# Flamingo block on one core: P·V with V's high and low halves side by side, and the halves added on VectorE

## The chip, the cores and the metric

One core of a Trainium2 chip runs the whole program. The metric is the device time in microseconds (us) of one execution; lower is better. TensorE (PE) multiplies, VectorE (DVE) and ScalarE (ACT) read PSUM and write SBUF, GpSimd (POOL) works on SBUF only, and SyncE (SP) issues most DMAs.

## The reference

64 sequences ("batches") of 128 tokens with 256 features pass through gated cross attention with 16 heads of 16, then through a mixture of 16 experts, each of which picks 64 tokens of every batch. The kernel treats the 64 batches as 8 groups of 8. Cut to what the change touches:

```python
attn = jnp.einsum('bhqd,bhkd->bhqk', q, k) * scale
attn_w = jax.nn.softmax(attn, axis=-1)
out = jnp.einsum('bhqk,bhkd->bhqd', attn_w, v)     # P.V, one head: 128x128 times 128x16
out = out.transpose(0, 2, 1, 3).reshape(B, S, D)
out = jnp.einsum('bsd,ed->bse', out, Wo) + bo
```

## The kernel before

Every fp32 operand of a matmul is split into an fp16 high half (HI) and an fp16 remainder (LO), and a product is three matmuls accumulated in PSUM: HI·HI, HI·LO, LO·HI (`three_pass`, L40). For P·V the stationary operand is the turned probabilities `PT` of one head (128x128) and the moving one is `V` of that head: 16 columns and a 17th that is 1 in the high half and 0 in the low half, so that column 17 of the result is the softmax's denominator. The 16 heads of a batch lie side by side in one PSUM bank, `small`, as `att_ps`, 17 columns each. `V` has three slots (batch n uses n % 3), with all high halves ahead of all low halves. DVE's `divide` takes the reciprocal of the 16 denominators into `den` (L1424), and `att_out` multiplies `att_ps` by it into `att` (L1430).

The program has two parts. In the first (batches up to 15, about the first 200 us) attention runs alone. In the second, 128 units of expert work follow each other, four slots f each; two units make a step t of eight slots s = 0 to 7, and a step carries one batch of attention along with it (steps 16 to 64; after that only expert work is left). A slot of PE is: `up_gate` (six 512-column matmuls into G_ps), an attention piece, `up_value` (six into V_ps), another attention piece, `down` (twelve 256-column matmuls into Y_ps) and `gather` (two matmuls). At the first slot of a unit `select` (L993) comes behind `up_gate`. The order on each engine is the order in which the code is written; engines meet at semaphores alone.

P·V is done in four chunks of four heads, c = 0 to 3 (`weigh_v`, L822). From batch 24 on (`by_dma`), the probabilities are turned by SP's DMA and not by PE; for these batches chunks 0 and 1 of batch t stand in slots 5 and 7 of step t, and chunks 2 and 3 in slots 1 and 3 of step t + 1. The PSUM bank `banks[1]`, into which PE turned the probabilities of earlier batches, is unused from then on.

Around it on DVE, slot 3 of step t is: `add_att`, `gate` (L1568, reads G_ps), `minima` (L1374), `gated` (L1575, reads V_ps and so frees it). Slot 4 is: `bias_qk` (L1468), which waits for POOL's `rotate_sin` (L626) to have read the old `qk`; `weighted` (L1553, empties Y_ps, for which PE's `select` waits); `p_low` (L1380, two operands in SBUF); `slots_of` (L1561, reads what `select` wrote); `divide` and `att_out` of batch t - 1; `gate`, for which PE's next `up_gate` waits; `h_stats` (L1447); `gated`. POOL's slot 4 is `add_rows` (L699, a DMA that POOL issues) and `rotate_sum` (L635). Once in each group of eight steps a step also carries the first pieces of the routing (L1489 to L1498), and the step behind it the last.

`H` is a ring of 24 slots for the normalised batches, from which `gather` picks tokens; POOL's `split_h` (L595) waits until the gathers of the batch that it overwrites are done.

Of the kernel before, what the change touches and what calls it, by code (L numbers as in the profile page):

```python
# [13 lines left out]
P = 128  # L14
HEADS = 16
# [8 lines left out]

ATT_UP = 16.0
SEL = 6
RING = 24
START = 16
FIRST = -5
HI, LO = 0, 1  # L30
# [2 lines left out]
def need(engine, semaphore, value):  # L33

    if isinstance(value, int) and value <= 0:
        return
    engine.wait_ge(semaphore, value)  # L37
# [12 lines left out]
def flamingo_kernel(nc, io):  # L50
# [14 lines left out]
    with ctx:  # L65
        def sb(name, shape, dt=F32):
            return ctx.enter_context(nc.sbuf_tensor(name, shape, dt))
# [4 lines left out]
        def sem(name):  # L72
            return ctx.enter_context(nc.semaphore(name))
# [52 lines left out]
        KS = sb("KS", [P, 2, PAIRS * P + 64], F16)  # L126
        QT = sb("QT", [P, 2, PAIRS, P], F16)
        KT = sb("KT", [P, 2, 2, PAIRS, P], F16)
        V = sb("V", [P, 3, 2, HEADS, HD + 1], F16)
        mn = sb("mn", [P, 2, 4])  # L130
        Pr = sb("Pr", [P, 2, 4, P])
        PT = sb("PT", [P, 2, 2, 4, P], F16)
        den = sb("den", [P, HEADS])
        att = sb("att", [P, HEADS, HD])
        att16 = sb("att16", [P, 2, D], F16)
        attT = sb("attT", [P, 2, K, P], F16)
        x1 = sb("x1", [P, 2, D])
# [50 lines left out]
        G_ps, V_ps, Y_ps, X_ps = banks[4:8]  # L188
        first_banks = [X_ps, Y_ps, V_ps, G_ps]
        att_ps = small[:, 0:HEADS * (HD + 1)].rearrange("p (h d) -> p h d", d=HD + 1)  # L190
        sel = Y_ps[:, D:D + TILES * 2 * SEL].rearrange("p (t b c) -> p t b c", t=TILES, b=2)

        def S_bank(n, c):
# [7 lines left out]
        def by_dma(n):  # L201

            return n >= DMA_FROM
# [14 lines left out]
        def v_cols(n):  # L218
            return vo_bank[:, 0:D] if n - 2 < START else M_ps[:, 0:D]
# [71 lines left out]
        s_pv = sem("pv")  # L291
        s_recip_den = sem("recip_den")
        s_att_sb = sem("att_sb")
        s_o_done = sem("o_done")
        s_x1_done = sem("x1_done")
        s_x1_out = sem("x1_out")
# [262 lines left out]
        def _(pool):  # L559
            pool.memset(QS[:, :, :, :], 0.0).then_inc(s_zero_set, 1)  # L560
            pool.memset(KS[:, :, :], 0.0).then_inc(s_zero_set, 1)
            pool.memset(sixteen[:, :], ATT_UP).then_inc(s_zero_set, 1)
            pool.memset(V[:, :, HI, :, HD:HD + 1], 1.0).then_inc(s_v_ones, 1)
            pool.memset(V[:, :, LO, :, HD:HD + 1], 0.0).then_inc(s_v_ones, 1)
            pool.memset(eps[:, :], LN_EPS).then_inc(s_zero_set, 1)
            pool.memset(minus_half[:, :], -0.5).then_inc(s_zero_set, 1)
            pool.memset(zeros[:, :], 0.0).then_inc(s_tk_free, 1)
# [27 lines left out]
            def split_h(n):  # L595
                if has(n):
                    pool.wait_ge(s_h_sb, n + 1)
                    if n >= RING:
                        pool.wait_ge(s_x_ps, 16 * (4 * (n // GB - 3) + 3) + 2 * (n % GB) + 2)
                    pool.tensor_copy(H[:, n % RING, HI, :], h32[:, :]).then_inc(s_h_hi, 1)  # L600
                    pool.wait_ge(s_h_hi, n + 1)
                    pool.tensor_tensor(H[:, n % RING, LO, :], h32[:, :], H[:, n % RING, HI, :],
                                       ALU.subtract).then_inc(s_h_lo, 1)
# [148 lines left out]
        def _(pe):  # L752

            pe.wait_ge(s_ident_in, 16)
            for w in range(4):
# [3 lines left out]
                        mm = pe.transpose(banks[w][:, (k * K + c) * P:(k * K + c + 1) * P],  # L759
                                          w_raw[:, w, c, k * P:(k + 1) * P], ident[:, :])  # L760
                mm.then_inc(s_wT_ps, 1)
            pe.wait_ge(s_v_ones, 2)
            pe.wait_ge(s_zero_set, 5)
            pe.wait_ge(s_wT_lo, 4)

# [56 lines left out]
            def weigh_v(n, c):  # L822
                if not has(n):
                    return
                g = 4 * n + c
                if c == 0:
                    pe.wait_ge(s_v_lo, n + 1)
                    need(pe, s_att_sb, n)
                if by_dma(n):
                    pe.wait_ge(s_pT_in, 16 * (turned(n, c) + 1))  # L830
                else:
                    pe.wait_ge(s_p_lo, g + 1)
                for hh in range(4):
                    h = 2 * (4 * (c // 2) + hh) + c % 2
                    mm = three_pass(pe, att_ps[:, h, :], lambda a, k: PT[:, c % 2, a, hh, :],
                                    lambda b, k: V[:, n % 3, b, h, :], [0])
                mm.then_inc(s_pv, 1)

            def turn_x(n):
# [280 lines left out]
        def _(act):  # L1120
# [1 line left out]
                return act.activation(out, in_, ACT.Copy, scale=scale)  # L1122

            act.wait_ge(s_zero_set, 5)
            act.wait_ge(s_v_ones, 2)

            def weights(m, u):
                act.wait_ge(w_in[m], 16 * (u + 1))
# [82 lines left out]
            def v_high(n):  # L1211
                if has(n):
                    act.wait_ge(s_v_done_ps, n + 1)
                    if n - 2 < START:
                        need(act, s_x1_done, min(n - 2, START - 2))
                    need(act, s_pv, 4 * (n - 2))
                    high(V[:, n % 3, HI, :, 0:HD], v_cols(n).rearrange("p (h d) -> p h d", d=HD),
                         1.0 / W_UP).then_inc(s_v_hi, 1)

            def tk_exp(g):  # L1220
# [138 lines left out]
        def _(dve):  # L1359
# [61 lines left out]
            def divide(n):  # L1421
                if has(n):
                    dve.wait_ge(s_pv, 4 * (n + 1))
                    dve.reciprocal(den[:, :], att_ps[:, :, HD]).then_inc(s_recip_den, 1)  # L1424

            def att_out(n):
                if has(n):
                    dve.wait_ge(s_recip_den, n + 1)
                    need(dve, s_att_lo, n)
                    dve.scalar_tensor_tensor(out=att[:, :, :], in0=att_ps[:, :, 0:HD], scalar=ATT_UP,  # L1430
                                             in1=den[:, :].unsqueeze(2).broadcast_to([P, HEADS, HD]),
                                             op0=ALU.mult, op1=ALU.mult).then_inc(s_att_sb, 1)

# [45 lines left out]
            def v_low(n):  # L1479
                if has(n):  # L1480
                    dve.wait_ge(s_v_hi, n + 1)
                    low(V[:, n % 3, LO, :, 0:HD], v_cols(n).rearrange("p (h d) -> p h d", d=HD),
                        V[:, n % 3, HI, :, 0:HD], 1.0 / W_UP).then_inc(s_v_lo, 1)

            def routing(g, piece):

# [168 lines left out]
            for u in range(UNITS):  # L1655
                q, i, t = u // QE, u % QE, START + u // 2
                for f in range(FC):
                    s = 4 * (u % 2) + f
                    g, k = routed(t)
                    if s == 4:  # L1660
                        bias_qk(t + 3)
                    if previous(u, f)[0] >= 1:
                        weighted(previous(u, f)[0] - 1, previous(u, f)[1])
                    if s == 0:
                        p_low(t - 1, 3 if by_dma(t - 1) else 2)
                    if s == 4:
                        p_low(t, 1 if by_dma(t) else 0)
                    if f == 0 and u:
                        slots_of(u - 1)
                    if s == 1:  # L1670
                        if not x_by_dma(t + 3):
                            x_low(t + 3)
                        x_stats(t + 5)
                    if s == 2:
                        if not by_dma(t - 1):
                            p_low(t - 1, 3)
                        if by_dma(t):
                            p_low(t, 0)
                        x_moments(t + 5)
                    if s == 3:  # L1680
                        add_att(t - 2)
                    if s == (4 if by_dma(t - 1) else 3):
                        divide(t - 1)
                        att_out(t - 1)
                    if s == 5:
                        logits(t - 4)
                        h_moments(t - 2)
                    if s == 6:
                        p_low(t, 2 if by_dma(t) else 1)
                    if s == 7 and x_by_dma(t + 4):  # L1690
                        x_low(t + 4)
                    if s == 2 and g is not None and k == 0:
                        routing(g, 0)

                    gate(u, f)
                    if f == 0 and i == 0 and q + 1 < NQ:
                        picks(q + 1, 0)
                    if s == 0:
                        route_gate(t - 4)
                    if s == 4:  # L1700
                        h_stats(t - 2)
                    if g is not None:
                        for piece in PIECES[k][s]:
                            if piece:
                                routing(g, piece)
                    if s == 1:
                        minima(t, 1)
                    if s == 3:
                        minima(t, 2)
                    if s == 5:  # L1710
                        minima(t, 3)
                    if s == 7:
                        v_low(t + 2)
                        minima(t + 1, 0)
                        norm_h(t - 2)
                    gated(u, f)
                    if f == 2 and i + 1 < QE and q + 1 < NQ:
                        picks(q + 1, i + 1)
                    if f == 0 and u < E:
                        weights(2, u)  # L1720
                    if f in (1, 2) and u + 1 < E:
                        weights(f - 1, u + 1)
# [55 lines left out]
```

## Time and profile before

| | us |
|---|---|
| median of 3 runs | 2668.23 (2666.47 to 2668.77) |
| profiled execution, its own time | 2667.05 |
| its span, first to last instruction | 2665.2 |
| PE busy | 2572.2 (97%) |
| POOL busy | 2081.5 (78%) |
| DVE busy | 1925.6 (72%) |
| ACT busy | 1569.2 (59%) |

PE is busy for 97% of the span, and the rest of its time lies mostly in the first part. Since matmuls overlap, busy time doesn't tell what one of them costs in a row of many: that is read as the distance between starts. The last P·V matmul starts at 2130.5 us.

### The profile page before, as it was taken

To read this page: it belongs to the slowest core of one execution; us is meant where nothing else is said; L and a number is where in the kernel's file an instruction comes from. 1 tells how busy PE (TensorE), PEld (TensorE's weight loads), DVE (VectorE), ACT (ScalarE), POOL (GpSimd) and SP (SyncE) were. 2 spreads that over 40 slices of the span, in tenths; PEclk is the share of its full clock that TensorE was granted. 3 is DMA by queue.
4 is the path that set the end of the run, shared out by engine and by line. 5 is a ranking of instruction groups with operands and counts; after the bars stand their busy time and mean duration, and the time that the engine had idled before them with its cause. 6 is when DMAs were issued, how large, how long until landed. Compare 5 with 4: busy or idle time off the path is not lost. (4 is left out here: it accounts for less than half of the span.)

```text
span 2665.2 us, 61102 instructions
## 1 busy us (share of the span) xinstructions
PE 2572.2 (97%) x20640; PEld 1708.7 (64%) x20640; DVE 1925.6 (72%) x3665; ACT 1569.2 (59%) x3646; POOL 2081.5 (78%) x1994
## 2 busy tenths in 40 slices
PE   6888999999999999999999999999999999999997
PEld 4775666666666666666666666666666666666664
DVE  5887889777886877777787787878777655555543
ACT  5887676665665666566656656656665544444442
POOL 5776887878888888888888888888878776666666
PEclk8999999999999999999999999999999999999999
DMA  5876888879989989988987998899898755555554
GB/s 138 164 151 162 207 223 201 210 155 182 194 169 185 183 175 196 174 185 181 197 178 165 200 180 183 181 180 193 171 194 168 166 133 127 126 128 127 127 129 89
DMA packets 665651, 451.63 MB, mean 169 GB/s; under 512 B 499456, under 2 KB 608000, under 8 KB 665344
## 3 DMA queue, kind: packets, MB, share of 16 engines
q1 hardware_dynamic: 591616, 380.59, 56.8%
q0 software_dynamic: 73728, 67.14, 21.9%
q8 instruction: 169, 2.77, 0.4%
q14 instruction: 138, 1.13, 0.1%
HBM read 228.43 MB, written 100.66 MB: 123 GB/s over the span
## 5 line engine op out<-in xcount | busy, mean ns | idle before, releaser
L45 PE MATMUL bank<-X,W 128*128 128x512 f16 x6144 | 1458.4, 380 | 2.0 <-ACT X L1122 1.5
L699 POOL DMA_INDIRECT out_dram<-Y,slot_row x512 | 820.9, 1603 | 199.9 <-DVE Y L1553 115.9
L45 PEld LDWEIGHTS bank<-X,W 128*128 128x128 f16 x6144 | 582.8, 98 | 545.4 <-issue 2.2
L688 POOL TENSOR_TENSOR U<-sg,U 128x512 f16<-128x512 f32 x512 | 654.5, 1278 | 292.0 <-ACT U L1122 291.1
L45 PE MATMUL bank<-W,U 128*128 128x256 f16 x6144 | 757.5, 273 | 2.4 <-DVE Y L1553 1.7
L45 PEld LDWEIGHTS bank<-W,U 128*128 128x128 f16 x6144 | 590.4, 98 | 106.1 <-DVE Y L1553 2.6
L1122 ACT ACTIVATE U<-sg 128x512 f16<-128x512 f32 x512 | 323.9, 633 | 532.1 <-DVE sg L1575 529.2
L1568 DVE SCALAR_TENSOR_TENSOR sg<-sg,bank 128x512 f32<-128x512 f32 x512 | 350.9, 685 | 367.4 <-ACT sg L1256 364.2
L1256 ACT ACTIVATE sg<-bank 128x512 f32<-128x512 f32 x512 | 305.5, 597 | 296.7 <-PE bank L45 278.6
L1122 ACT ACTIVATE X<-bank 128x512 f16<-128x512 f32 (+1 forms) x513 | 302.0, 594 | 173.4 <-PE bank L952 161.8
L1575 DVE SCALAR_TENSOR_TENSOR sg<-bank,sg 128x512 f32<-128x512 f32 x512 | 349.9, 683 | 19.7 <-DVE sg L1568 0.9
L1553 DVE TENSOR_SCALAR Y<-bank,slots 128x256 f32<-128x256 f32 x512 | 245.1, 479 | 161.3 <-PE bank L45 159.2
L1150 ACT ACTIVATE Pr<-bank,mn 128x128 f32<-128x128 f32 x1024 | 291.3, 376 | 4.6 <-DVE mn L1374 4.5
L952 PE MATMUL bank<-pick,H 128*128 128x256 f16 x1024 | 195.0, 273 | 2.8 <-DVE pick L1542 1.4
L1542 DVE TENSOR_TENSOR pick<-POS,iota 128x512 f16<-128x512 f16 x128 | 179.4, 1404 | 0.0
L1374 DVE TENSOR_REDUCE mn<-bank 128x4 f32<-128x512 f32 x256 | 174.2, 680 | 1.1 <-PE bank L808 1.0
L45 PE MATMUL bank<-WT,xT 128*128 128x256 f16 x1152 | 155.3, 283 | 13.0 <-DVE xT L1418 6.4
L1380 DVE TENSOR_TENSOR w_raw<-Pr,w_raw 128x512 f16<-128x512 f32 x160 | 164.3, 1027 | 0.0
L45 PEld LDWEIGHTS bank<-V,PT 128*128 128x128 f16 x3072 | 111.9, 96 | 69.5 <-DVE PT L1385 26.5
L45 PEld LDWEIGHTS bank<-WT,xT 128*128 128x128 f16 x1152 | 109.9, 100 | 41.0 <-ACT r_z L1139 11.9
L45 PE MATMUL bank<-V,PT 128*128 128x17 f16 x3072 | 116.4, 172 | 19.1 <-DVE PT L1385 18.6
L626 POOL TENSOR_TENSOR rot_b<-qk,rope 128x256 f32<-128x256 f32 x128 | 115.4, 1120 | 0.0
(129 smaller groups left out, 2634.5 us busy)
## 6 DMA issues: line engine op xcount, KB each, us to landing
W<-w_split SPq DMA_DIRECT2D x336, 512.0 KB, 6.1
w_raw<-in_w_dram SPq DMA_DIRECT2D x48, 512.0 KB, 5.0
w_split<-W SPq DMA_DIRECT2D x48, 512.0 KB, 3.5
x_in<-in_x_dram SPq DMA_DIRECT2D x64, 128.0 KB, 4.0
c_in<-in_ctx_dram SPq DMA_DIRECT2D x64, 128.0 KB
x_res<-in_x_dram SPq DMA_DIRECT2D x64, 128.0 KB
out_dram<-x SPq DMA_DIRECT2D x64, 128.0 KB
out_dram<-Y,slot_row POOLq DMA_INDIRECT x512
```

The lines of the kernel that those rows point to most:

```text
L45: mm = eng.matmul(out, stationary(a, k), moving(b, k), start=(first and n == 0), stop=(last and n == len(todo) - 1), skip_group_check=True)
L688: pool.tensor_tensor(U[:, u % 2, LO, f, :], sg[:, f % 2, :], U[:, u % 2, HI, f, :], ALU.subtract).then_inc(s_u_lo, 1)
L699: pool.indirect_dma_start(out=out_rows, out_offset=bass.IndirectOffsetOnAxis(ap=slot_row[:, u % 2, t:t + 1], axis=0), in_=Y[:, t, :], in_o ...
L952: mm = pe.matmul(dst[:, 256 * k:256 * (k + 1)], H[:, n % RING, half, k * P:(k + 1) * P], pick[:, q % 2, b // 2, :, b % 2, :], start=True, ...
L1122: return act.activation(out, in_, ACT.Copy, scale=scale)
L1150: a = act.activation(Pr[:, c % 2, h, :], S_bank(n, c)[:, h * P:(h + 1) * P], ACT.Exp, bias=mn[:, c % 2, h:h + 1], scale=-1.0)
L1256: act.activation(sg[:, f % 2, :], G_ps[:, :], ACT.Tanh, scale=0.5 / W_UP).then_inc(s_th_done, 1)
L1374: dve.tensor_reduce(mn[:, c % 2, :], S_bank(n, c)[:, :].rearrange("p (h k) -> p h k", h=4), AX_X, ALU.min).then_inc(s_min_done, 1)
L1542: dve.tensor_tensor(pick[:, q % 2, b2, :, :, :], pos.rearrange("p b i -> p i b").unsqueeze(3).broadcast_to([P, QE, 2, TOP]), iota[:, :].un ...
L1553: dve.tensor_scalar(Y[:, t, :], Y_ps[:, 0:D], slots[:, u % 2, t, 0:1], None, ALU.mult).then_inc(s_y_sb, 1)
L1568: dve.scalar_tensor_tensor(out=sg[:, f % 2, :], in0=sg[:, f % 2, :], scalar=1.0, in1=G_ps[:, :], op0=ALU.add, op1=ALU.mult).then_inc(s_gat ...
L1575: dve.scalar_tensor_tensor(out=sg[:, f % 2, :], in0=V_ps[:, :], scalar=0.5 / (W_UP * W_UP), in1=sg[:, f % 2, :], op0=ALU.mult, op1=ALU.mul ...
```

## The change

For the batches whose probabilities are turned by DMA (24 to 63), a head's V is now one row of 33 columns: 16 high, a 1, 16 low. One matmul with the high half of the probabilities multiplies all 33, a second with the low half multiplies the first 17 and is accumulated onto them. High·high + low·high and the denominator stand in columns 0 to 16, high·low in columns 17 to 32. 16 heads of 33 columns don't fit one bank, so heads 0 to 7 go to `small` and heads 8 to 15 to `banks[1]`. Two matmuls a head take the place of three. DVE now copies columns 17 to 32 of each bank to the new buffer `att_sum`, adds columns 0 to 15, and multiplies the sum, which is in SBUF, by `den`. `divide` moves from slot 4 to the end of slot 3, behind `gated`; `att_out` stays in slot 4. For batches 0 to 23 there are three matmuls as before, the second with 16 columns where it had 17. One memset of V takes the place of two, and the ring H has 22 slots where it had 24, with the wait rewritten for this size.

```diff
-RING = 24
+RING = 22
-        V = sb("V", [P, 3, 2, HEADS, HD + 1], F16)
+        V = sb("V", [P, 3, HEADS, 2 * HD + 1], F16)
+        att_sum = sb("att_sum", [P, HEADS, HD])
+        VW, HH = 2 * HD + 1, HEADS // 2
+        att_half = [b[:, 0:HH * VW].rearrange("p (h d) -> p h d", d=VW) for b in (small, banks[1])]
...
-                        pool.wait_ge(s_x_ps, 16 * (4 * (n // GB - 3) + 3) + 2 * (n % GB) + 2)
+                        pool.wait_ge(s_x_ps, 16 * (4 * ((n - RING) // GB) + 3) + 2 * ((n - RING) % GB) + 2)
...
+                if (n, c) == (DMA_FROM, 2):
+                    pe.wait_ge(s_p_lo, 4 * DMA_FROM)
...
-                    mm = three_pass(pe, att_ps[:, h, :], lambda a, k: PT[:, c % 2, a, hh, :],
-                                    lambda b, k: V[:, n % 3, b, h, :], [0])
+                    hi, lo, v = PT[:, c % 2, HI, hh, :], PT[:, c % 2, LO, hh, :], V[:, n % 3, h, :]
+                    if by_dma(n):
+                        out = att_half[c // 2][:, h % HH, :]
+                        pe.matmul(out, hi, v, start=True, stop=False, skip_group_check=True)
+                    else:
+                        out = att_ps[:, h, :]
+                        pe.matmul(out, hi, v[:, 0:HD + 1], start=True, stop=False, skip_group_check=True)
+                        pe.matmul(out[:, 0:HD], hi, v[:, HD + 1:VW], start=False, stop=False,
+                                  skip_group_check=True)
+                    mm = pe.matmul(out[:, 0:HD + 1], lo, v[:, 0:HD + 1], start=False, stop=True,
+                                   skip_group_check=True)
...
             def divide(n):
                 if has(n):
                     dve.wait_ge(s_pv, 4 * (n + 1))
-                    dve.reciprocal(den[:, :], att_ps[:, :, HD]).then_inc(s_recip_den, 1)
+                    if by_dma(n):
+                        need(dve, s_att_sb, n)
+                        for b in range(2):
+                            dve.reciprocal(den[:, HH * b:HH * (b + 1)], att_half[b][:, :, HD])
+                            a = dve.tensor_copy(att_sum[:, HH * b:HH * (b + 1), :], att_half[b][:, :, HD + 1:VW])
+                        a.then_inc(s_recip_den, 1)
+                    else:
+                        dve.reciprocal(den[:, :], att_ps[:, :, HD]).then_inc(s_recip_den, 1)
...
                     dve.wait_ge(s_recip_den, n + 1)
+                    if by_dma(n):
+                        for b in range(2):
+                            a = dve.tensor_tensor(att_sum[:, HH * b:HH * (b + 1), :], att_half[b][:, :, 0:HD],
+                                                  att_sum[:, HH * b:HH * (b + 1), :], ALU.add)
+                        a.then_inc(s_att_part, 1)
+                        dve.wait_ge(s_att_part, n - DMA_FROM + 1)
                     need(dve, s_att_lo, n)
-                    dve.scalar_tensor_tensor(out=att[:, :, :], in0=att_ps[:, :, 0:HD], scalar=ATT_UP,
+                    whole = att_sum[:, :, :] if by_dma(n) else att_ps[:, :, 0:HD]
+                    dve.scalar_tensor_tensor(out=att[:, :, :], in0=whole, scalar=ATT_UP,
...
-                    if s == (4 if by_dma(t - 1) else 3):
+                    if s == 3 and not by_dma(t - 1):
                         divide(t - 1)
+                        att_out(t - 1)
+                    if s == 4 and by_dma(t - 1):
                         att_out(t - 1)
...
                     gated(u, f)
+                    if s == 3 and by_dma(t - 1):
+                        divide(t - 1)
```

On PE, slot 3 of a step whose batch is turned by DMA (`bank5` is V_ps, `WT4,xT` the projection of q and k). Before:

```order
L808 MATMUL bank0<-KT,QT 128x128 x4
L45 MATMUL bank5<-X,W2 128x512 x6
L45 MATMUL bank2<-V,PT 128x17 x12
L45 MATMUL bank3<-WT4,xT 128x256 x12
L45 MATMUL bank6<-W3,U 128x256 x12
```

And of the changed kernel, where the pair shown stands once for each of the four heads:

```order
L811 MATMUL bank0<-KT,QT 128x128 x4
L45 MATMUL bank5<-X,W2 128x512 x6
L843 MATMUL bank1<-V,PT 128x33
L849 MATMUL bank1<-V,PT 128x17
...
L45 MATMUL bank3<-WT4,xT 128x256 x12
L45 MATMUL bank6<-W3,U 128x256 x12
```

Eight matmuls stand where twelve stood, and nothing else changes place on PE.

On DVE, from slot 3's last instructions to slot 4's `gate` in the same step (`bank4` is G_ps, `bank6` Y_ps, `w1_raw` the buffer of the split probabilities). Before:

```order
L1374 TENSOR_REDUCE mn<-bank0 128x4
L1575 SCALAR_TENSOR_TENSOR sg<-bank5,sg 128x512
L1468 SCALAR_TENSOR_TENSOR qk<-bank3,bqk 128x512
L1553 TENSOR_SCALAR Y<-bank6,slots 128x256
L1380 TENSOR_TENSOR w1_raw<-Pr,w1_raw 128x512
L1561 TENSOR_REDUCE slots<-bank6 64x8 x2
L1424 RECIPROCAL den<-bank2 128x16
L1430 SCALAR_TENSOR_TENSOR att<-bank2,den 128x256
L1568 SCALAR_TENSOR_TENSOR sg<-sg,bank4 128x512
```

And of the changed kernel:

```order
L1603 SCALAR_TENSOR_TENSOR sg<-bank5,sg 128x512
L1441 RECIPROCAL den<-bank2 128x8
L1442 COPY att_sum<-bank2 128x128
L1441 RECIPROCAL den<-bank1 128x8
L1442 COPY att_sum<-bank1 128x128
L1496 SCALAR_TENSOR_TENSOR qk<-bank3,bqk 128x512
L1581 TENSOR_SCALAR Y<-bank6,slots 128x256
L1394 TENSOR_TENSOR w1_raw<-Pr,w1_raw 128x512
L1589 TENSOR_REDUCE slots<-bank6 64x8 x2
L1452 TENSOR_TENSOR att_sum<-bank2,att_sum 128x128
L1452 TENSOR_TENSOR att_sum<-bank1,att_sum 128x128
L1458 SCALAR_TENSOR_TENSOR att<-att_sum,den 128x256
```

Four instructions stand ahead of `bias_qk` in the place of one reciprocal behind `slots_of`, two adds stand ahead of the multiplication, and both tensor operands of the multiplication (L1458) are now in SBUF.

## Rows read from the trace of the kernel before

**Rows 1.** The page: busy times, and PE's granted clock in 40 slices (tenths).
```profile
PE 2572.2 (97%) x20640; PEld 1708.7 (64%) x20640; DVE 1925.6 (72%) x3665; ACT 1569.2 (59%) x3646; POOL 2081.5 (78%) x1994
...
PEclk8999999999999999999999999999999999999999
```

**Rows 2.** Busy time by stretch: PE, weight loads, DVE, ACT, POOL, granted clock, DMA.
```profile
1100.00:1400.00 300.00, 297.14 (x2422) 196.19 (x2420) 235.25 (x429) 181.32 (x433) 251.00 (x241) 1.00 0.90 182
```

**Rows 3.** PE's waits, 800 to 1100 us: total, times, longest.
```profile
PE bank L993 <- DVE Y L1553: 2.4, 3, 1.9
```

**Rows 4.** Timeline of PE, ordinary step: start, duration, instruction, count.
```profile
1202.56 0.39 PE L808 MATMUL bank<-KT,QT 128*128 128x128 f16 x4
1202.78 1.46 PE L45 MATMUL bank<-X,W 128*128 128x512 f16 x6
1204.08 0.45 PE L45 MATMUL bank<-V,PT 128*128 128x17 f16 x12
1204.39 1.47 PE L45 MATMUL bank<-WT,xT 128*128 128x256 f16 x12
...
1208.52 0.25 PE L993 MATMUL bank<-AUX,pick 128*128 128x12 bf16 x4
...
1211.55 1.46 PE L45 MATMUL bank<-X,W 128*128 128x512 f16 x6
```

**Rows 5.** Tile PT: durations in ns (min/median/max) of what writes or reads it.
```profile
L486 SPq DMA_TRANSPOSE PT<-w_raw x160: 1233/1246/3141, 574.4 to 2115.4; - x160
```

**Rows 6.** Timeline of DVE, same step, slots 3 and 4.
```profile
1207.16 0.69 DVE L1468 SCALAR_TENSOR_TENSOR qk<-bank,bqk 128x512 f32<-128x512 f32 x1 [1.75 <-POOL rot_b L626]
1207.77 0.47 DVE L1553 TENSOR_SCALAR Y<-bank,slots 128x256 f32<-128x256 f32 x1
...
1209.20 0.26 DVE L1424 RECIPROCAL den<-bank 128x16 f32<-128x16 f32 x1
1209.50 0.43 DVE L1430 SCALAR_TENSOR_TENSOR att<-bank,den 128x256 f32<-128x256 f32 x1
1209.84 0.68 DVE L1568 SCALAR_TENSOR_TENSOR sg<-sg,bank 128x512 f32<-128x512 f32 x1
```

**Rows 7.** Timeline of DVE, last routing step: idle ahead of `bias_qk`, a 128-element operation.
```profile
1089.40 0.69 DVE L1468 SCALAR_TENSOR_TENSOR qk<-bank,bqk 128x512 f32<-128x512 f32 x1 [1.17 <-POOL rot_b L626]
...
1102.03 0.28 DVE L1534 TENSOR_TENSOR t_pos<-t_cum,t_msk 128x128 f32<-128x128 f32 x1
```

**Rows 8.** Timeline of POOL, the ordinary step's slot 4.
```profile
1209.07 1.58 POOL L699 DMA_INDIRECT out_dram<-Y,slot_row  x1 [0.90 <-DVE Y L1553]
1210.09 1.85 POOL L635 TENSOR_TENSOR rot_a<-rot_a,rot_b 128x512 f32<-128x512 f32 x1
```

**Rows 9.** Timeline of all engines, first routing step, slot 4.
```profile
1051.80 0.37 DVE L1561 TENSOR_REDUCE slots<-bank 64x8 f32<-64x24 f32 x2 [0.48 <-PE bank L993]
...
1052.20 0.26 DVE L1424 RECIPROCAL den<-bank 128x16 f32<-128x16 f32 x1
...
1052.57 1.87 POOL L635 TENSOR_TENSOR rot_a<-rot_a,rot_b 128x512 f32<-128x512 f32 x1
...
1052.83 0.68 DVE L1568 SCALAR_TENSOR_TENSOR sg<-sg,bank 128x512 f32<-128x512 f32 x1
...
1054.51 1.46 PE L45 MATMUL bank<-X,W 128*128 128x512 f16 x6
```

**Rows 10.** Timelines of DVE, then POOL: `picks` and what POOL runs beside it.
```profile
1081.82 3.23 DVE L1542 TENSOR_TENSOR pick<-POS,iota 128x512 f16<-128x512 f16 x1
...
1081.55 1.84 POOL L619 TENSOR_TENSOR rot_a<-qk,rope 128x512 f32<-128x512 f32 x1
1082.78 1.72 POOL L688 TENSOR_TENSOR U<-sg,U 128x512 f16<-128x512 f32 x1
```

**Rows 11.** Lines L1380 and L1430, 600 to 2100 us: durations in ns, min/median/max.
```profile
L1380 DVE TENSOR_TENSOR w_raw<-Pr,w_raw x155: 674/770/2186, 602.3 to 2096.7; 128x512 f16<-128x512 f32 x155
...
L1430 DVE SCALAR_TENSOR_TENSOR att<-bank,den x39: 424/424/426, 623.9 to 2098.7; 128x256 f32<-128x256 f32 x39
```

More of the change, by code:

```diff
@@ L293, in flamingo_kernel @@
         s_att_sb = sem("att_sb")
+        s_att_part = sem("att_part")
         s_o_done = sem("o_done")
@@ L562, in _ @@
             pool.memset(sixteen[:, :], ATT_UP).then_inc(s_zero_set, 1)
-            pool.memset(V[:, :, HI, :, HD:HD + 1], 1.0).then_inc(s_v_ones, 1)
-            pool.memset(V[:, :, LO, :, HD:HD + 1], 0.0).then_inc(s_v_ones, 1)
+            pool.memset(V[:, :, :, HD:HD + 1], 1.0).then_inc(s_v_ones, 1)
             pool.memset(eps[:, :], LN_EPS).then_inc(s_zero_set, 1)
@@ L761, in _ @@
                 mm.then_inc(s_wT_ps, 1)
-            pe.wait_ge(s_v_ones, 2)
+            pe.wait_ge(s_v_ones, 1)
             pe.wait_ge(s_zero_set, 5)
@@ L1124, in _ @@
             act.wait_ge(s_zero_set, 5)
-            act.wait_ge(s_v_ones, 2)
+            act.wait_ge(s_v_ones, 1)
             def weights(m, u):
@@ L1216, in v_high @@
                     need(act, s_pv, 4 * (n - 2))
-                    high(V[:, n % 3, HI, :, 0:HD], v_cols(n).rearrange("p (h d) -> p h d", d=HD),
+                    high(V[:, n % 3, :, 0:HD], v_cols(n).rearrange("p (h d) -> p h d", d=HD),
                          1.0 / W_UP).then_inc(s_v_hi, 1)
@@ L1481, in v_low @@
                     dve.wait_ge(s_v_hi, n + 1)
-                    low(V[:, n % 3, LO, :, 0:HD], v_cols(n).rearrange("p (h d) -> p h d", d=HD),
-                        V[:, n % 3, HI, :, 0:HD], 1.0 / W_UP).then_inc(s_v_lo, 1)
+                    low(V[:, n % 3, :, HD + 1:VW], v_cols(n).rearrange("p (h d) -> p h d", d=HD),
+                        V[:, n % 3, :, 0:HD], 1.0 / W_UP).then_inc(s_v_lo, 1)
             def routing(g, piece):
```

## The prediction

> **What bounds the kernel now.** I read the page's busy times first, then a table of busy time by stretch, then PE's waits, and last the timelines of PE, DVE and POOL around one P·V. The page has PE busy for 97% of the span, at a granted clock that reads 9 or more tenths nearly everywhere, its upper level of 2.4 GHz [rows 1]. Between 1100 and 1400 us PE is busy 297.14 of 300 us, DVE 235.25, POOL 251.00 and ACT 181.32 [rows 2]. The others have room on the average, so the price of PE's work sets the time as long as nobody is late for PE. PE's waits in such a stretch are few: three at `select` (L993) for DVE's `weighted`, 2.4 us together, the longest 1.9 [rows 3]. They recur in each group of eight steps around the routing. So there are two questions: what does a removed matmul give back, and does the longer work on DVE make it late for PE?
>
> **PE: what goes.** The trace has 160 turned chunks [rows 5], 40 batches of four. Each chunk loses four matmuls of twelve with their weight loads: 640 in all. Their mean duration says little, as they overlap; starts tell. The twelve P·V matmuls of a chunk start at 1204.08 and the next block starts at 1204.39: 0.31 us, 26 ns for each [rows 4]. The four matmuls of `select` with 12 columns take 0.14 us up to the next block, not less for each than those with 17, so at this width columns don't set the price. Four with 128 columns (L808) take 0.22, 55 ns each [rows 4]. Removing 640 at 26 ns gives 16.6 us.
>
> The matmul that stays gets 33 columns where it had 17, and no row shows 33. From below its price is that of 17 columns, 26 ns (a wider one can't be expected to be cheaper); from above it is that of 128 columns, 55 ns, which would cost 640 x 29 ns = 18.6 us and eat the whole gain. I take 26 ns, since 12 columns are no cheaper than 17 and 33 is far nearer to them than to 128; a straight line between 17 and 128 columns would give 30 ns, 2.7 us back. The Trainium skill (TensorE: Matmul & The Clock Gate, "Back-to-back issue gap") has one price for every width of 1 to 64 columns; by it the 33 columns cost nothing and the sum stays 16.6.
>
> The batches before 24 keep three matmuls; one column fewer is worth nothing at 26 ns. The new wait for `s_p_lo` is passed once, long after its event. With 22 slots in H, `split_h(n)` in step n + 3 needs the gathers of batch n - 22, which the code issues at least four steps before; with 24 there was more room, and neither waits. The memset is at the start, beside the first loads. All nothing.
>
> **DVE, slot 3.** Four instructions now stand between `gated` and `bias_qk`: twice a reciprocal of 8 and a copy of 128 elements out of PSUM. The reciprocal of 16 takes 0.26 us, an operation on 128 elements 0.28 [rows 6, 7], and in a queue each next one starts some 0.08 before the last ends (1207.16 + 0.69 against 1207.77, [rows 6]). Two at about 0.13 and two at 0.20 make 0.65 us; bounds are 0.4 (all at the price of the smallest) and 1.1 (none overlaps). P·V's matmuls have all started by 1204.39 [rows 4], and `gated` ends at 1205.41, 1.75 ahead of `bias_qk` [rows 6], so they don't wait. Behind them is an idle time of 1.75 us in an ordinary step, in which DVE waits for POOL's `rotate_sin`, and of 1.17 in the routing steps [rows 6, 7]. Both cover it: nothing. Without the cover, `weighted` and `select` would be late at once, since `weighted` ends at 1208.24 and `select` starts at 1208.52 [rows 4, 6].
>
> **DVE, slot 4.** The reciprocal goes (0.30 from its start to the next), and two adds of 128 elements with one operand in PSUM come, 0.21 + 0.29, and 0.04 for the wait on their own semaphore. Net +0.25 us ahead of `gate`; bounds +0.1 and +0.5. Behind it are queued `gate`, `h_stats`, `gated`. `gate` ends at 1210.52 and PE's next `up_gate` starts at 1211.55 [rows 4, 6]: 1.0 us of room. Covered in an ordinary step. Each P·V that is shorter by 0.1 us takes 0.1 of such room, which is also there.
>
> **The multiplication moves to SBUF.** L1430 reads one operand from PSUM and takes 424 to 426 ns in all 39 records. L1380, with two operands in SBUF, takes 674 to 2186 [rows 11], and `picks`, also with both in SBUF, is stretched to 3.23 us while POOL runs L619 and L688: it ends 0.55 after the second of these [rows 10]. So a DVE instruction with two SBUF operands that starts behind a POOL operation is held until POOL is through. The changed multiplication joins this kind. The Trainium skill (SBUF — State Buffer, "SBUF: two separate sides") states this as an exclusive lock on a port pair that VectorE shares with GpSimd: who starts first has it for the whole instruction. The trace agrees, with the 3.23 us.
>
> Who is first in slot 4? In an ordinary step the reciprocal starts 1.43 us after `weighted` [rows 6]. In its place the adds start; with 0.21, 0.29 and 0.04 the multiplication starts at +1.97. POOL's `rotate_sum` (L635) starts at 1210.09, +2.32 [rows 8]. It comes first by 0.35 us and isn't held. In the first routing step, though, DVE waits 0.48 for `select`, and the reciprocal starts at 1052.20, 0.37 ahead of `rotate_sum` at 1052.57 [rows 9]. The adds take 0.54, so the multiplication comes 0.17 too late, or 0.07 with `select` 0.1 earlier. It is then held to the end of L635 (1054.44) and ends 0.3 behind that, and `gate` starts about 1.8 us later than now. Its room to PE's `up_gate` (1053.51 to 1054.51) is 1.0, so PE waits 0.9. There is one such step in each group, five for batches 24 to 63: 4.5 us lost. Bounds: 0 and 5 x 1.8 = 9.
>
> **Waits that take part of the gain.** At the three waits of [rows 3] PE is held by a chain of POOL, `bias_qk` and `weighted`. PE work saved ahead of such a wait lengthens it. One chunk, 0.1 us, lies between the start of that chain and the wait: 3 x 0.1 x 5 = 1.5 us. For small losses elsewhere in the routing steps I take 0.5; the bounds of both are 0 and 4.
>
> **Sum.** -16.6 + 4.5 + 1.5 + 0.5 = -10.1 us. The profiled execution took 2667.05 (span 2665.2 and 1.85 around it), so it would take 2657; the median of the three runs is 1.2 above it. From 2668.2 this gives **2658 us**.
>
> **Rivals.**
>
> *The multiplication is first in the routing steps too.* The 0.07 to 0.17 us by which I have it late are as small as my errors on the adds. Then the 4.5 us aren't lost: 2668 - 14.6 = 2654 us.
>
> *The gain doesn't arrive.* Either 33 columns cost up to 55 ns, or DVE's queue, 0.25 later behind slot 4, meets POOL elsewhere in a worse way: L1380's median of 770 and maximum of 2186 ns show how much such meetings are worth [rows 11]. Against it: room on both sides of most waits is 0.3 to 2 us. With the whole of the 2.7 us or more of width and some 6 of new holds this is 2666 us.
>
> *Slower: the multiplication is held in every step.* It decides at +2.32: if the adds, the wait between them and the multiplication, or a later `slots_of` bring it 0.35 us later than I reckon, `rotate_sum` is first in the ordinary step too. It would be held until +4.17 and `gate` would start at about +4.4 where it is at +2.07 [rows 6, 8]. Less 1.0 of room, PE waits 1.35 us in each of 35 more steps, 47 us: 2658 + 47 = 2705 us. For it speaks how near the two starts are, against it that every term is read from a row of about the same size.
>
> **How the numbers follow.** Forecast 2658 (2655 to 2662): 0.53. First in the routing steps too, 2654: 0.2. Gain doesn't arrive, around 2666: 0.16. Held everywhere, 2705: 0.11. About 0.2%, 5.3 us, is what a measurement of this kernel can tell from no change, so 2662.9 to 2673.6 is "same". Faster: 0.53 + 0.2 and a little of the third, 0.74. Same: 0.15. Slower: 0.11. The range holds the first three cases: from 2651 (no hold and no lengthened waits, 16.6 off) to 2667. Held everywhere is left out, with 0.11, and what lies beyond the edges.
>
> **What would show it.** In the profile of the changed kernel, eight P·V matmuls take 0.21 us from start to start of the next block (0.31 before); more means that width costs. PE has 640 matmuls fewer. The four instructions of `divide` end before POOL's `rotate_sin` does, and the idle time ahead of `bias_qk` falls to about 1.1 in an ordinary step, 0.5 in a routing step. The multiplication takes 0.4 us in ordinary steps and about 2 in five routing steps, where PE waits for `gate`. If it takes 2 us everywhere, the slower rival is right. If it never does and PE still waits more than before, the loss is at another meeting of DVE and POOL. I would be wrong in the sum, too, if the waits for `select` grew by more than 0.1 each.

## The result and the profile after

| | before | after |
|---|---|---|
| median, us | 2668.5 (2666.47 to 2669.66, 4 runs) | 2728.23 (2726.46 to 2729.72, 4 runs) |
| profiled execution, us | 2667.05 | 2729.72 |
| its span, us | 2665.2 | 2727.7 |

The ratio is 1.022, with an interval of 1.0207 to 1.0233. The change makes the kernel slower by 60 us, where 2658 was forecast: outside the range, and on the other side.

The first look goes to PE, as in [rows 1]. From the page of the changed kernel:

```profile
PE 2565.9 (94%) x20000; PEld 1685.6 (62%) x20000; DVE 1980.9 (73%) x3865; ACT 1567.5 (57%) x3646; POOL 2097.9 (77%) x1993
...
PEclk8899999999999999999999999999999999999999
```

The 640 matmuls are gone, the granted clock is where it was (0.986 in the mean, 0.989 before), and PE's share fell from 97% to 94%: PE has less to do and stands idle more. Who keeps it waiting is in the table of PE's waits, 620 to 2250 us (the waiting group and its releaser, total us, times, longest); the largest groups are shown. Before:

```profile
PE bank L993 <- DVE Y L1553: 9.1, 10, 1.9
```

After:

```profile
PE bank L45 <- DVE sg L1596: 44.0, 32, 1.6
PE bank L1007 <- DVE Y L1581: 20.7, 35, 3.0
```

Two new waits stand there: `up_gate` for DVE's `gate` (L1596), 32 times some 1.4 us, and `select` (L1007) for `weighted` (L1581) in nearly every step where it was one step in four. The first is that of the slower rival. The timeline of an ordinary step of the changed kernel, in the place of [rows 4, 6, 8], shows how it arises (start, duration, instruction; in brackets the idle time ahead of it and its releaser):

```profile
1234.07 0.69 DVE L1496 SCALAR_TENSOR_TENSOR qk<-bank,bqk 128x512 f32<-128x512 f32 x1 [1.22 <-POOL rot_b L629]
1234.68 0.48 DVE L1581 TENSOR_SCALAR Y<-bank,slots 128x256 f32<-128x256 f32 x1
...
1235.41 0.24 PE L1007 MATMUL bank<-AUX,pick 128*128 128x12 bf16 x4 [0.45 <-DVE Y L1581]
...
1235.98 1.58 POOL L702 DMA_INDIRECT out_dram<-Y,slot_row  x1 [0.90 <-DVE Y L1581]
1236.10 0.49 DVE L1452 TENSOR_TENSOR att_sum<-bank,att_sum 128x128 f32<-128x128 f32 x2
...
1236.62 2.53 DVE L1458 SCALAR_TENSOR_TENSOR att<-att_sum,den 128x256 f32<-128x256 f32 x1
...
1237.01 1.85 POOL L638 TENSOR_TENSOR rot_a<-rot_a,rot_b 128x512 f32<-128x512 f32 x1
...
1239.07 0.68 DVE L1596 SCALAR_TENSOR_TENSOR sg<-sg,bank 128x512 f32<-128x512 f32 x1
...
1239.81 1.47 PE L45 MATMUL bank<-X,W 128*128 128x512 f16 x6 [1.21 <-DVE sg L1596]
```

The multiplication (L1458) starts 1.94 us after `weighted` and takes 2.53 us instead of 0.43. POOL's `rotate_sum` (L638) has a record that begins 0.39 us later, at +2.33, and ends at 1238.86; the multiplication ends 0.29 behind that. It was held, though by the records it was first. So it is in 35 of the 40 batches, as the group of the line shows (durations in ns, min/median/max):

```profile
L1458 DVE SCALAR_TENSOR_TENSOR att<-att_sum,den x40: 424/2555/2564, 626.2 to 2197.0; 128x256 f32<-128x256 f32 x40
```

The five free ones: three at the end, where no batch is left to rotate, and two steps of one group's routing. There `add_rows` (L702) comes late, and `rotate_sum` with it; one of the two, DVE's timeline, then POOL's:

```profile
1438.17 0.42 DVE L1458 SCALAR_TENSOR_TENSOR att<-att_sum,den 128x256 f32<-128x256 f32 x1
```
```profile
1438.28 1.77 POOL L702 DMA_INDIRECT out_dram<-Y,slot_row  x1 [1.62 <-ACT slot_row L1136]
1439.50 1.85 POOL L638 TENSOR_TENSOR rot_a<-rot_a,rot_b 128x512 f32<-128x512 f32 x1
```

Here the multiplication leads by 1.33 us and isn't held. By the forecast the routing steps were the only ones to be held; two of them are the only ones, while there is something to rotate, that aren't.

The PE side came out as forecast. Timeline of PE of the changed kernel, a P·V chunk:

```profile
1202.28 0.18 PE L843 MATMUL bank<-V,PT 128*128 128x33 f16 x1
1202.30 0.17 PE L849 MATMUL bank<-V,PT 128*128 128x17 f16 x1
1202.33 0.18 PE L843 MATMUL bank<-V,PT 128*128 128x33 f16 x1
...
1202.45 0.17 PE L849 MATMUL bank<-V,PT 128*128 128x17 f16 x1
1202.48 0.49 PE L45 MATMUL bank<-hT,rw 128*128 128x128 f16 x6
```

Eight matmuls take 0.20 us to the next block, 25 ns each. Over all chunks the next start comes 26 ns after a matmul with 33 columns and 25 ns after one with 17.

### The profile page after: what moved, and what is told of

It is laid out like the page before. It is cut to its first block and busy times, and to the rows that moved or that the text cites. A ratio compares the mean times of both kernels' runs of the same rounds, so it can differ in the third digit from the quotient of the medians.

```text
span 2727.7 us, 60064 instructions
## 1 busy us (share of the span) xinstructions
PE 2565.9 (94%) x20000; PEld 1685.6 (62%) x20000; DVE 1980.9 (73%) x3865; ACT 1567.5 (57%) x3646; POOL 2097.9 (77%) x1993
## 5 line engine op out<-in xcount | busy, mean ns | idle before, releaser
L702 POOL DMA_INDIRECT out_dram<-Y,slot_row x512 | 813.6, 1589 | 195.7 <-DVE Y L1581 115.4
L691 POOL TENSOR_TENSOR U<-sg,U 128x512 f16<-128x512 f32 x512 | 673.9, 1316 | 341.3 <-ACT U L1136 340.9
L1596 DVE SCALAR_TENSOR_TENSOR sg<-sg,bank 128x512 f32<-128x512 f32 x512 | 350.9, 685 | 418.8 <-ACT sg L1270 416.5
L1581 DVE TENSOR_SCALAR Y<-bank,slots 128x256 f32<-128x256 f32 x512 | 245.0, 478 | 132.5 <-PE bank L45 131.6
L1570 DVE TENSOR_TENSOR pick<-POS,iota 128x512 f16<-128x512 f16 x128 | 202.8, 1586 | 0.0
L1394 DVE TENSOR_TENSOR w_raw<-Pr,w_raw 128x512 f16<-128x512 f32 x160 | 123.7, 773 | 0.0
L622 POOL TENSOR_TENSOR rot_a<-qk,rope 128x512 f32<-128x512 f32 x64 | 107.1, 1673 | 4.8 <-DVE qk L1496 4.3
L966 PEld LDWEIGHTS bank<-pick,H 128*128 128x128 f16 x1024 | 98.0, 98 | 19.2 <-issue 5.3
```

The source lines that it names most:

```text
L691: pool.tensor_tensor(U[:, u % 2, LO, f, :], sg[:, f % 2, :], U[:, u % 2, HI, f, :], ALU.subtract).then_inc(s_u_lo, 1)
L702: pool.indirect_dma_start(out=out_rows, out_offset=bass.IndirectOffsetOnAxis(ap=slot_row[:, u % 2, t:t + 1], axis=0), in_=Y[:, t, :], in_o ...
L966: mm = pe.matmul(dst[:, 256 * k:256 * (k + 1)], H[:, n % RING, half, k * P:(k + 1) * P], pick[:, q % 2, b // 2, :, b % 2, :], start=True, ...
L1570: dve.tensor_tensor(pick[:, q % 2, b2, :, :, :], pos.rearrange("p b i -> p i b").unsqueeze(3).broadcast_to([P, QE, 2, TOP]), iota[:, :].un ...
L1581: dve.tensor_scalar(Y[:, t, :], Y_ps[:, 0:D], slots[:, u % 2, t, 0:1], None, ALU.mult).then_inc(s_y_sb, 1)
L1596: dve.scalar_tensor_tensor(out=sg[:, f % 2, :], in0=sg[:, f % 2, :], scalar=1.0, in1=G_ps[:, :], op0=ALU.add, op1=ALU.mult).then_inc(s_gat ...
```

## The experiments

The theory: the multiplication with both tensor operands in SBUF is held by POOL, in every ordinary step, and this costs the 60 us and hides the gain on PE. Rivals: the cost lies in the two banks, in the extra work on DVE or in the pair matmuls themselves; or POOL's DMA, not `rotate_sum`, is what holds.

**Operand in PSUM.** The adds write back into PSUM, and the multiplication, one for each bank, reads there.

```diff
-    a = dve.tensor_tensor(att_sum[:, HH * b:HH * (b + 1), :], att_half[b][:, :, 0:HD],
+    a = dve.tensor_tensor(att_half[b][:, :, 0:HD], att_half[b][:, :, 0:HD],
                           att_sum[:, HH * b:HH * (b + 1), :], ALU.add)
```

> The changed kernel, but for batches 24 to 63 the two adds write their sum back into PSUM (columns 0 to 15 of each bank), and two multiplications of 128 elements read it from there, one for each bank. PE's work and divide are those of the changed kernel; DVE has one instruction more and none of them has two operands in SBUF. Theory A (the multiplication with two SBUF operands is held by POOL until rotate_sum ends): both multiplications take about 0.29 us, gate of slot 4 starts about 0.5 us later than in the kernel before and is covered, and the time is 2652 to 2660 us. Theory B (the loss is DVE's longer queue of instructions, whatever they read): no better than the changed kernel, 2725 to 2735 us.

Measured: 2667.97 us, beside 2668.7 of before; ratio 1.000 (0.9991 to 1.0008). Line of the multiplication, then the largest group of PE's waits, 620 to 2250 us:

```profile
L1460 DVE SCALAR_TENSOR_TENSOR att<-bank,den x80: 278/286/292, 626.5 to 2136.1; 128x128 f32<-128x128 f32 x80
```
```profile
PE bank L1007 <- DVE Y L1588: 15.4, 17, 3.0
```

The hold is gone and so is the wait for `gate`: 60 us come back with the place of one operand. But the time is that of before, not 16.6 us under it, and above the 2652 to 2660 us expected.

**The hold alone, in the kernel before.** P·V stays as it was; its result is copied to SBUF and multiplied from there, and the ring has 22 slots.

```diff
+    dve.tensor_copy(att_sum[:, :, :], att_ps[:, :, 0:HD]).then_inc(s_att_part, 1)
+    dve.wait_ge(s_att_part, n - DMA_FROM + 1)
-    dve.scalar_tensor_tensor(out=att[:, :, :], in0=att_ps[:, :, 0:HD], ...
+    dve.scalar_tensor_tensor(out=att[:, :, :], in0=whole, ...
```

> The kernel before with H's ring of 22, and for batches 24 to 63 one copy of the 256 results from PSUM to SBUF ahead of the multiplication, which then reads two operands in SBUF; three matmuls a head and divide in slot 4 as before. Theory A (hold): the multiplication starts about 2.1 us after weighted and is held to the end of rotate_sum as in the changed kernel, 2.0 to 2.6 us each; the loss of the changed kernel without its gain on PE, 2735 to 2748 us. Theory B (queue length, or the two banks and the 33 columns): one more copy of 0.35 us is covered by the 1.0 us of room, 2666 to 2672 us.

Measured: 2733.03 us, ratio 1.0246 (1.0232 to 1.0261), a little under the 2735 to 2748 expected, with the changed kernel's two waits:

```profile
PE bank L45 <- DVE sg L1574: 40.6, 31, 1.5
PE bank L995 <- DVE Y L1559: 16.5, 27, 2.8
```

The whole loss arises without pair matmuls and second bank; and the run before this one kept all the adds and copies on DVE and had none of it. So neither the banks nor the matmuls nor the extra work on DVE make it.

**Which POOL instruction holds.** `rotate_sum` goes to slot 5; `add_rows` stays in slot 4.

```diff
-                    if s == 4:
+                    if s == 5:
                         rotate_sum(t + 2)
```

> The changed kernel with POOL's rotate_sum in slot 5 where it was in slot 4, so that in slot 4 POOL runs u_low and then add_rows, its DMA, alone beside the multiplication. Theory A1 (rotate_sum holds the multiplication although its record starts 0.39 us later): multiplication 0.42 us, 2654 to 2668 us (qk_high in slot 5 may wait for rotate_sum). Theory A2 (the DMA that POOL issues holds it): multiplication still over 1 us, 2690 to 2735 us.

Measured: 2721.85 us, ratio 1.0202 (1.0188 to 1.0217). The multiplication's line, and DVE and POOL in one step:

```profile
L1458 DVE SCALAR_TENSOR_TENSOR att<-att_sum,den x40: 424/425/426, 625.8 to 2188.6; 128x256 f32<-128x256 f32 x40
```
```profile
1232.13 1.58 POOL L702 DMA_INDIRECT out_dram<-Y,slot_row  x1 [0.90 <-DVE Y L1581]
...
1232.77 0.42 DVE L1458 SCALAR_TENSOR_TENSOR att<-att_sum,den 128x256 f32<-128x256 f32 x1
```

Never held, though in 38 of the 40 batches it starts in the middle of POOL's DMA issue: `rotate_sum` is the holder. The time misses what was expected of it (2654 to 2668 us), since `rotate_sum` has its own customers. ACT, later PE:

```profile
1237.82 1.83 POOL L638 TENSOR_TENSOR rot_a<-rot_a,rot_b 128x512 f32<-128x512 f32 x1
...
1239.68 0.63 ACT L1136 ACTIVATE QS<-rot_a 128x512 f16<-128x512 f32 x1 [1.69 <-POOL rot_a L638]
...
1242.80 0.83 PE L45 MATMUL bank<-WT,xT 128*128 128x256 f16 x6 [0.58 <-ACT r_z L1153]
```

ACT's queue stands behind the split of the rotated queries, and PE waits for what comes after it, 34 times, 26.8 us in all. One wait was traded for another.

**The multiplication elsewhere.** Both keep its operands in SBUF. In one, `att_out` stands at the end of slot 4, behind `gated`; in the other ahead of `p_low`.

> The changed kernel with att_out (adds and multiplication) at the end of slot 4, behind gated. Theory A: the multiplication starts about 3.3 us after weighted, under a rotate_sum that ends at 4.2, so it is still held, but for 0.3 to 1.2 us and with gate and gated of slot 4 ahead of it; behind it only weighted of slot 5, which has over 1.5 us of room. 2652 to 2665 us. Theory B (instruction count): as the changed kernel, 2725 to 2735.

> The changed kernel with att_out (adds and multiplication) ahead of p_low in slot 4, so that the multiplication starts about 0.9 us after weighted and ends a full us before rotate_sum's record begins (+2.33), while p_low runs from about +1.3 to +2.0. Theory E1 (only an instruction that overlaps rotate_sum's record is held): neither is held, gate starts about as in e1_psum_sum, 2662 to 2672 us. Theory E2 (POOL takes the port some 0.4 us or more ahead of its record): the multiplication is free and p_low is held to +4.2, 2 us and more, 2720 to 2740 us.

Late: 2665.9 us, ratio 0.9989 (0.9979 to 0.9999), at the upper end of the 2652 to 2665 us expected. DVE and POOL in one step:

```profile
1211.39 1.86 POOL L638 TENSOR_TENSOR rot_a<-rot_a,rot_b 128x512 f32<-128x512 f32 x1
...
1212.57 2.08 DVE L1458 SCALAR_TENSOR_TENSOR att<-att_sum,den 128x256 f32<-128x256 f32 x1
1212.88 1.48 POOL L691 TENSOR_TENSOR U<-sg,U 128x512 f16<-128x512 f32 x1
```

It is held past the end of `rotate_sum` (1213.25) and through the POOL instruction queued behind it (to 1214.36), a median of 2.14 us over all batches, but nothing that PE needs soon stands behind it. The hold costs by its place, not by its length. In 14 of the 40 batches it isn't held (at most 0.45 us); in ten of these `u_low` (L691) begins 0.31 to 0.33 us behind it, with POOL idle before.

Early: 2676.42 us, ratio 1.0038 (1.0025 to 1.0052), above the 2662 to 2672 us expected if nothing is held, though 36 of the 40 multiplications take 0.43 us or less:

```profile
1247.60 0.43 DVE L1458 SCALAR_TENSOR_TENSOR att<-att_sum,den 128x256 f32<-128x256 f32 x1
...
1247.99 2.08 POOL L702 DMA_INDIRECT out_dram<-Y,slot_row  x1 [0.90 <-DVE Y L1581]
1248.54 0.37 DVE L1589 TENSOR_REDUCE slots<-bank 64x8 f32<-64x24 f32 x2
...
1249.01 1.47 PE L45 MATMUL bank<-W,U 128*128 128x256 f16 x12 [0.16 <-issue]
1249.53 1.85 POOL L638 TENSOR_TENSOR rot_a<-rot_a,rot_b 128x512 f32<-128x512 f32 x1
```

It starts 1.93 us ahead of `rotate_sum` and isn't held. Now `slots_of` (L1589) is late and PE's `down` with it, in 25 steps; those rows sum to 4.8 us, and the rest of the loss wasn't traced.

**What a short lead is worth.** The lead of 0.39 us didn't protect the multiplication. The traces hold other meetings of the kind; the next two are in the kernel before. `picks` (L1542, two operands in SBUF, 0.68 us where it is free) starts 0.13 us ahead of `rotate_cos` (L619), which is queued behind POOL's DMA issue, and is held for 3.63 us; another at 1900.33 leads by 0.14 and is held for 3.64. DVE, then POOL:

```profile
849.73 3.63 DVE L1542 TENSOR_TENSOR pick<-POS,iota 128x512 f16<-128x512 f16 x1
```
```profile
849.86 1.83 POOL L619 TENSOR_TENSOR rot_a<-qk,rope 128x512 f32<-128x512 f32 x1
```

`p_low` starts 0.01 to 0.45 us ahead of a `u_low` (L688) for which POOL stood idle, 29 times from 600 us on, and is never held:

```profile
1099.05 0.68 DVE L1380 TENSOR_TENSOR w_raw<-Pr,w_raw 128x512 f16<-128x512 f32 x1
```
```profile
1099.49 1.25 POOL L688 TENSOR_TENSOR U<-sg,U 128x512 f16<-128x512 f32 x1 [1.48 <-ACT U L1122]
```

Over `rotate_sum`, queued behind `add_rows`, all 65 multiplications of the changed kernel and of the one with the copy to SBUF that lead by 0.07 to 0.45 us are held. Two of the latter lead by 0.90 and 0.94 and are free; one of them:

```profile
1438.56 0.42 DVE L1436 SCALAR_TENSOR_TENSOR att<-att_sum,den 128x256 f32<-128x256 f32 x1
```
```profile
1439.46 1.85 POOL L637 TENSOR_TENSOR rot_a<-rot_a,rot_b 128x512 f32<-128x512 f32 x1
```

So the lead alone doesn't decide. The held ones have in common that the POOL instruction stands behind POOL's DMA issue, while the issue's record still runs. But that isn't the whole rule: in the two kernels of the last pair below, `p_low` leads `qk_low` (L680, L683) in that same place by 0.12 to 0.13 us, eight times, and isn't held. What decides stays open.

**Where the gain went.** Without the hold PE still gained nothing. The distance from one `select` to the second next is an ordinary step. PE's timeline of the kernel before, then of the one with the operand in PSUM:

```profile
1170.13 0.25 PE L993 MATMUL bank<-AUX,pick 128*128 128x12 bf16 x4
...
1208.52 0.25 PE L993 MATMUL bank<-AUX,pick 128*128 128x12 bf16 x4
```
```profile
1249.97 0.26 PE L1007 MATMUL bank<-AUX,pick 128*128 128x12 bf16 x4
...
1288.19 0.26 PE L1007 MATMUL bank<-AUX,pick 128*128 128x12 bf16 x4
```

That is 38.39 us and 38.22, where four chunks shorter by 0.1 us should give 37.99. The theory: POOL's queue between slot 6 and `rotate_sin`, for which `bias_qk`, `weighted` and so `select` wait, has become the limit. Rival: the adds and copies on DVE are. POOL's `rstd`, three small instructions, was moved ahead of this stretch, from slot 6 to 5: in the kernel with the operand in PSUM, in the kernel before as a control, and in the changed kernel.

```diff
-                    if s == 5 and not by_dma(t - 1):
-                        att_low(t - 1)
-                    if s == 6:
+                    if s == 5:
+                        if not by_dma(t - 1):
+                            att_low(t - 1)
                         rstd(t)
+                    if s == 6:
```

> e1_psum_sum with POOL's rstd (three small operations, about 2.1 us) in slot 5, where POOL idles 1.65 us before u_low, and not in slot 6. Theory C (what e1_psum_sum saves on PE is lost at select because POOL works without a gap from slot 6 to rotate_sin in slot 4, and bias_qk and weighted hang on it): POOL's rotate_cos starts some 2 us earlier, the waits for select fall under 8 us in all (24.3 in e1_psum_sum), and the time is 2645 to 2656 us. Theory D (the loss is DVE's longer divide ahead of bias_qk, or the clock): no change, 2664 to 2670 us.

> The kernel before with POOL's rstd in slot 5 alone. Theory C: PE isn't held by POOL in its ordinary steps, so only the waits around the routing shrink, by up to 9 us: 2659 to 2667 us, that is 12 to 17 us more than e5_psum_rstd5. Theory D: as e5_psum_rstd5, or unchanged with it.

> The changed kernel with POOL's rstd in slot 5 alone. Theory A with C: the multiplication is still held to the end of rotate_sum, since both hang on weighted of slot 4, and PE waits about 1.5 us at up_gate in each of some 33 steps; the waits for select go: 2700 to 2712 us. If the hold depended on how far POOL lags, it would vanish: 2650 to 2665.

Measured: 2654.73 us (ratio 0.9954, 0.994 to 0.9967), 2667.3 (1.000, 0.9991 to 1.001) and 2700.38 (1.0129, 1.0114 to 1.0145). `select` in the first of them:

```profile
1221.42 0.25 PE L1008 MATMUL bank<-AUX,pick 128*128 128x12 bf16 x4
...
1259.41 0.25 PE L1008 MATMUL bank<-AUX,pick 128*128 128x12 bf16 x4
```

37.99 us, the full 0.4, in every second step (the others stay near 38.2). The DVE work is the same in both, so the rival falls. The waits for `select` fell from 15.4 to 10.4 us, less than was expected of the move; four long ones of 2 us remain, each at the routing of a group. In the kernel before, the same move is worth nothing, where up to 9 us had been expected of it: in the ordinary steps POOL became the limit only as PE grew faster. In the changed kernel it brings some 26 to 28 us (28 by the two times, 26 with each taken against the kernel before in its own comparison), but its multiplication is still held (median 2555 ns), and its waits are

```profile
PE bank L45 <- DVE sg L1597: 40.6, 33, 1.6
PE bank L1008 <- DVE Y L1582: 10.5, 10, 3.1
```

against 44.0 and 20.7: the waits for `gate` stay, 25 small ones for `select` go. Of the 35 in the changed kernel 17 are there without the hold too (the operand in PSUM); the others come with the hold. The likely way is that with `gated` late, POOL starts its run to the next `rotate_sin` late: ahead of the next `u_low` POOL is idle for 2.56 us at 1241.42, and for 0.24 at 1212.18 in the kernel before.

**The last wait.** The long waits for `select` take 2 us each. POOL's `split_weights` stands on the way to it, in slot 1; it was moved to slot 4 behind `rotate_sum`, with and without the pair matmuls.

```diff
                         rotate_sum(t + 2)
+                        g, k = routed(t - 2)
+                        if k == 0:
+                            split_weights(g)
```

> The kernel with the multiplications from PSUM and POOL's rstd in slot 5, and with POOL's split_weights moved as well, from slot 1 to slot 4 behind rotate_sum, so that less is queued on POOL ahead of the routing step's weights. Theory R (the select wait of a routing step, about 2 us once a group of batches, is POOL's own queue): five such waits become 1 to 1.8 us shorter each and a following half-clock stretch may go with them, 2645 to 2653 us. Theory S (that wait ends with DVE's picks, whose operands come from a chain that doesn't pass through split_weights): within 3 us of the same kernel without this move, 2652 to 2658 us.

> The kernel before with both of these moves on POOL (rstd in slot 5, split_weights in slot 4) and nothing else: the control. Theory R: shorter routing waits here too, 2658 to 2665 us. Theory S: the kernel before with rstd moved alone took 2667.3 us, so 2665 to 2670 us. By both, the difference from the other kernel of this pair is what the pair matmuls and one bank per half bring: 10 to 15 us.

Measured: 2647.42 us, ratio 0.994 (0.9926 to 0.9953), and for the control 2659.83, ratio 0.9979 (0.997 to 0.9988). PE's waits for `select`, 620 to 2250 us, of the first:

```profile
PE bank L1008 <- DVE Y L1589: 4.0, 15, 0.4
```

The longest is 0.4 us: it was POOL's queue. This is the fastest kernel of the study, 18 us under the one before in its comparison. Of these the control has 5.4; the other 12.4 are what the pair matmuls bring, the same as in the pair without this move (2667.3 - 2654.73 = 12.6).

## Why the prediction was wrong

**What bounds the kernel, and the price of a matmul: right.** 25 ns against 26, and 33 columns cost 1 ns more than 17. The Trainium skill's one price for 1 to 64 columns ("TensorE: Matmul & The Clock Gate", "Back-to-back issue gap") is borne out by this trace: the next start comes 26 ns after a 33-column matmul and 25 ns after a 17-column one. Nearly the whole gain of 16.6 us was there to be had, and 12.4 to 12.6 arrive where nothing holds. Of the last pair, the waits of PE from 620 to 2250 us sum to 10.4 us with the pair matmuls and to 6.7 in the control; these 3.7 us and the 12.4 make 16.1.

**DVE, slot 3: right.** `divide`'s four instructions end ahead of `rotate_sin`, with 1.22 us of idle time left (forecast 1.1).

**DVE, slot 4: sizes right.** The multiplication starts at +1.94, forecast +1.97; `rotate_sum` at +2.33, forecast +2.32.

**The multiplication moves to SBUF: this step failed**, at "It comes first by 0.35 us and isn't held." Both starts were forecast to 0.03 us and the conclusion was still wrong. It took "who is first" to be a matter of the beginning of the records, to the tenth of a microsecond. With a lead of 0.39 us (here) the instruction is held, to POOL's end plus 0.29; with 0.15 as well (1237.81 against 1237.96, the kernel before with the copy to SBUF); with 0.90 or more it is free. For this pair of instructions the point at which it decides lies between 0.45 and 0.90 us. The Trainium skill's rule that who starts first has the port pair (SBUF — State Buffer, "SBUF: two separate sides") is not refuted by this if POOL takes the port before its record begins, which no run shows; but it can't be applied by the records to starts this near. A row for a doubt stood in the trace of before: [rows 10] show a `picks` that starts behind POOL's instruction, but the one at 849.73 starts 0.13 us ahead and is held all the same. The slower rival was tied to the same threshold, and so had only 0.11.

**The routing steps: wrong the other way.** A hold was forecast in five of them alone. They were held like all others, but for two that escaped, since `rotate_sum` comes 1 us later there.

**The size of the slower rival: 47 us, measured 46 to 60.** The waits for `gate` were forecast at 1.35 us and are about 1.4. With `rstd` moved, the hold costs 2700.38 - 2654.73 = 45.7 us, nearly the 47. Of the other 14 about 10 stand in the lists of PE's waits: moving `rstd` takes them from 69.3 to 55.5 us in the changed kernel, and only from 18.2 to 14.4 with the operand in PSUM. About half of these are waits for `select`, which the rival didn't have; the rest wasn't traced.

**Waits that take part of the gain: under-sized.** Forecast 1.5 us; without the hold it was all of it (2667.97 against 2668.7). The step counted only the three waits that the trace of before shows [rows 3], and took every other `select` to have room. The room there was under 0.3 us: `weighted` ends at 1208.24 and `select` starts at 1208.52 [rows 4, 6], the row that the prediction itself quotes for another purpose, while PE saves up to 0.4 us a step ahead of it. The listed waits grew only from 10.9 to 18.2 us: a wait is counted from the end of the record before it, and records of matmuls overlap by some 0.16 us (1202.78 + 1.46 against 1204.08 [rows 4]), so much of the loss shows only in the length of the steps.

**The sum closes.** An ordinary step of the changed kernel, PE's timeline:

```profile
1295.58 0.24 PE L1007 MATMUL bank<-AUX,pick 128*128 128x12 bf16 x4
...
1335.89 0.25 PE L1007 MATMUL bank<-AUX,pick 128*128 128x12 bf16 x4
```

40.3 us against 38.39, 1.9 more. As an estimate, 32 such steps, as many as there are waits for `gate`, make 61 us, against 60 measured.

## What to carry to other kernels

Before an operand moves from PSUM to SBUF, list what GpSimd runs within a microsecond or two on either side, and don't rely on a lead of a few tenths, least of all over an instruction queued behind another: leave the operand in PSUM, or put the instruction where nobody waits behind it. After a saving on the bounding engine, look for the second chain by its room in every step, not by the waits that it already causes; what stands in it is worth moving even where the same move brought nothing before. Here the saving paid only with both mended.

## What the runs showed of the hardware

- A DVE instruction with two SBUF operands was held by a GpSimd elementwise instruction whose record begins 0.39 us after its own (2.53 us against 0.43), and so were all 65 with a lead of 0.07 to 0.45 us over `rotate_sum`; none was with a lead of 0.90 us or more.
- The same leads cost nothing over other instructions: 0.01 to 0.45 us ahead of a `u_low` that began after idle time, 29 of 29 in the kernel before took 0.68 us or less.
- GpSimd's DMA issue alone doesn't hold it: 424 to 426 ns in 40 of 40, 38 of which start while L702 runs. In the kernel with the early multiplication L702 took 2.08 us in the place of 1.58; DVE's two-SBUF instructions run beside its start there.
- Held once, it stays held through the next queued GpSimd instruction: started at 1212.57, it ended 0.29 us behind L691, not behind L638, which had ended 1.4 us before.
